# A fused decoder layer on eight cores: two weight sums move from GpSimd to VectorE, two softmax units are shifted on VectorE, and TensorE's order is changed

**Trace summary.** How to read it: one execution, slowest core, us unless ns; L and a number is a source line. 1 busy time by engine, 2 the same in 40 slices (tenths; PEclk the granted TensorE clock), 3 DMA queues, 4 the chain that set the end, 5 groups by cost and what they waited for, 6 DMA issues and landing times.

```text
span 106.4 us, 2572 instructions; the slowest of 8 cores (104.7 to 106.4 us)
## 1 busy us (share of the span) xinstructions
PE 92.4 (87%) x873; PEld 71.3 (67%) x873; DVE 79.1 (74%) x286; ACT 64.8 (61%) x180; POOL 53.9 (51%) x74
## 2 busy tenths in 40 slices
PE   5999979689996849999999999998987969888891
PEld 2367537466774649999999797875754738555590
DVE  1938974849989855983998499969489798897641
ACT  5029993798985213949910365978849958471230
POOL 7140599999999999999420059990000110300000
PEclk9999999999999995799999999999999999999999
DMA  2699999999994000000000000000000000000001
GB/s 76 125 267 232 300 283 333 328 316 339 325 294 156 9 3 6 0 0 0 0 6 0 0 3 0 0 6 0 0 6 0 0 3 0 6 0 0 0 0 52
DMA packets 5581, 9.24 MB, mean 87 GB/s; under 512 B 448, under 2 KB 4672, under 8 KB 5568
## 3 DMA queue, kind: packets, MB, share of 16 engines
q1 hardware_dynamic: 5568, 9.08, 29.3%
HBM read 8.95 MB, written 0.13 MB: 85 GB/s over the span
## 4 chain that ended last, share of the span: by engine, by line
PE 35%; POOL 23%; ACT 13%; DVE 10%; DMA 8%; issue 4%; SPq 3%; POOLq 0%; DVEq 0%; ACTq 0%
POOL spl L735 14%; PE bank L985 14%; DMA spl<-in_spline 8%; POOL spl L744 8%; ACT probs L320 6%; PE bank L996 5%; PE bank L298 4%; DVE bank L467 3%; ACT keys L356 3%; PE bank L177 2%; PE bank L1018 2%; PE bank L333 2%; ACT ctx_kan_u L511 1%; PE bank L1027 1%; PE bank L1022 1%
## 5 line engine op out<-in xcount | busy, mean ns | idle before, releaser
L735 POOL TENSOR_TENSOR spl<-spl,scaler 128x384 f32<-128x384 f32 x24 | 23.4, 998 | 4.1 <-DMA spl<-in_spline 4.1
L333 PE MATMUL bank<-first,probs 128*128 128x128 f32 x112 | 18.7, 286 | 2.2 <-ACT keys L356 1.4
L320 ACT ACTIVATE probs<-bank,cross_row_max 128x256 f32<-128x256 f32 x32 | 13.4, 494 | 6.7 <-DVE cross_row_max L467 6.6
L333 PEld LDWEIGHTS bank<-first,probs 128*128 128x128 f32 x112 | 12.4, 140 | 7.3 <-ACT keys L356 2.5
L350 DVE COPY keys<-bank 128x512 f32<-128x512 f32 x18 | 12.3, 687 | 3.8 <-PE bank L333 3.8
L177 PE MATMUL bank<-idle_in 128*128 128x512 bf16 x43 | 14.0, 447 | 1.2 <-DVE idle_in L1203 1.2
L467 DVE CUSTOM_DVE_ANT_0 bank<-bank,mask_q 128x256 f32<-128x256 f32 x32 | 12.5, 458 | 2.1 <-PE bank L298 2.1
L320 ACT ACTIVATE probs<-bank,self_row_max 128x128 f32<-128x128 f32 (+1 forms) x32 | 11.0, 453 | 0.9 <-DVE self_row_max L445 0.9
L985 PE MATMUL bank<-ctx_kan_planes,spl 128*128 128x128 f32 x64 | 9.5, 301 | 2.0 <-POOL spl L744 2.0
L538 POOL TENSOR_TENSOR ctx_kan_planes<-ctx_kan_planes,cross_o_feat 128x128 f32<-128x128 f32 x2 | 0.9, 456 | 19.0 <-ACT ctx_kan_planes L505 19.0
L985 PEld LDWEIGHTS bank<-ctx_kan_planes,spl 128*128 128x128 f32 x64 | 8.7, 214 | 2.5 <-DVE ctx_kan_planes L596 2.1
(11 more groups left out here) (148 smaller groups left out, 205.5 us busy)
## 6 DMA issues: line engine op xcount, KB each, us to landing
spl<-in_spline SPq DMA_DIRECT2D x12, 384.0 KB, 11.3
out_w<-in_out_w SPq DMA_DIRECT2D x1, 640.0 KB, 12.9
base<-in_base SPq DMA_DIRECT2D x1, 576.0 KB, 13.3
rope_c<-in_rope SPq DMA_DIRECT2D x1, 576.0 KB, 13.3
ffn_i<-in_ffn SPq DMA_DIRECT2D x1, 576.0 KB, 13.7
scaler<-in_scaler SPq DMA_DIRECT2D x1, 384.0 KB, 5.1
uniform<-in_uniform SPq DMA_DIRECT2D x1, 256.0 KB, 10.1
mask_q<-in_mask_q SPq DMA_DIRECT2D x1, 256.0 KB, 11.2
```

Source lines behind the costliest of these rows:

```text
L320: nc.scalar.activation(probs[u % len(probs)][:, at], self.score_bank(u)[:, at], ACT.Exp, bias=self.row_max[t][:, h:h + 1], scale=self.sign ...
L333: last = nc.tensor.transpose(o[:, c:c + P], probs[u % len(probs)][:, (n * nk + kt) * P:(n * nk + kt + 1) * P], ident)
L735: nc.gpsimd.tensor_tensor(dst, spl[:, r, c], scaler[:, r], ALU.mult).then_inc(done, 1)
```

**Old kernel.**

- median of 3 runs: 108.47 us
- the profiled execution: 108.2 us
- its span, slowest core: 106.4 us
- spans of the 8 cores: 104.7 to 106.4 us
- TensorE products busy: 92.4 us (87%)
- VectorE busy: 79.1 us (74%)
- ScalarE busy: 64.8 us (61%)
- GpSimd busy: 53.9 us (51%)

**Reference program.**

```python
x = x + self_attention(layernorm(x))
x = x + cross_attention(layernorm(x), ctx, ctx)
x = x + ffn(layernorm(x))              # silu(gate) * up, 384 hidden

def self_attention(x):
    q, k = split(x @ qk_w + qk_b); v = x @ v_w
    attn = softmax(causal(q k^T / sqrt(8)))
    new = resid_gain * attn + skip_gain * eye - centre_gain * uniform
    return (new @ v) @ cproj_w

def kan_linear(x, base_w, spline_w, scaler):
    # 8 cubic B-splines of every input feature
    return silu(x) @ base_w.T + bases(x) @ (spline_w * scaler).T

def cross_attention(q, k, v):
    qkv = kan_linear(concat(q, k, v), ...)     # 384 -> 384
    q, k = rope(queries), rope(keys)
    return kan_linear(softmax(q k^T / sqrt(8) + mask) @ values, ...)
```

**Patch.** VectorE, and not GpSimd, adds the scaled blocks of the first two planes. The scalers of blocks 1 and 2 come in two transfers, the second behind the first spline transfer. For self score units 2 and 3, VectorE adds the negated maxima to the bank in place, and ScalarE then takes the exponential of all 512 columns in one instruction. The copy of unit 11 moves from VectorE to ScalarE. TensorE issues two idle products (`warm_up`) after each of the first three turns, its idle operand shrinks from 512 to 128 columns read four times, and the last two context planes for q and k come behind the flip, the first value products and the projection of tile 1.

```diff
-        idle_in = sb("idle_in", [P, 512], BF16)
+        idle_in = sb("idle_in", [P, P], BF16)
...
         def warm_up(pe, n, bank, start=True):
             for _ in range(n):
-                nc.tensor.matmul(bank[:], idle_in[:, 0:P], idle_in[:], start=start, stop=True, skip_group_check=True)
+                nc.tensor.matmul(bank[:].rearrange("p (n q) -> p n q", n=4), idle_in[:], idle_in[:].unsqueeze(1).broadcast_to([P, 4, P]), start=start, stop=True, skip_group_check=True)
...
+            def dve_shift(self, dve, u):
+                t, g, ls, nk = self.units[u]
+                h = g * HL + ls[0]
+                dve.wait_ge(self.s_max, u + 1)
+                o = self.score_bank(u)[:].rearrange("p (n k) -> p n k", n=len(ls))
+                nc.vector.tensor_tensor(o, o, self.row_max[t][:, h:h + len(ls)].unsqueeze(2).broadcast_to([P, len(ls), nk * P]),
+                                        ALU.add).then_inc(s_shifted, 1)
+
+            def act_exp_shifted(self, act, u, shifted):
+                act.wait_ge(s_shifted, shifted)
+                nc.scalar.activation(probs[u % len(probs)][:], self.score_bank(u)[:], ACT.Exp).then_inc(self.e_done, len(self.units[u][2]))
...
-                sp.dma_start(scaler[:, 1:3], a["scaler"][:, 1:3]).then_inc(ld["scaler"], 16)
+                sp.dma_start(scaler[:, 1], a["scaler"][:, 1]).then_inc(ld["scaler"], 16)
                 load_splines(1, 0)
+                sp.dma_start(scaler[:, 2], a["scaler"][:, 2]).then_inc(ld["scaler_v"], 16)
...
                 for i, c in enumerate(PLANE_ORDER):
                     scale(1, c, kan_w(1, c), ctx_scaled)
+                    if i == 0:
+                        pool.wait_ge(ld["scaler_v"], 16)
                     scale(2, c, spl[:, 2, c], ctx_v_scaled)
-                    pool.wait_ge(ctx_scaled, i + 1)
-                    pool.wait_ge(ctx_v_scaled, i + 1)
-                    nc.gpsimd.tensor_tensor(kan_w(1, c), kan_w(1, c), spl[:, 2, c], ALU.add).then_inc(kan_w_ready[1], 1)
+                    if i >= 2:
+                        pool.wait_ge(ctx_scaled, i + 1)
+                        pool.wait_ge(ctx_v_scaled, i + 1)
+                        nc.gpsimd.tensor_tensor(kan_w(1, c), kan_w(1, c), spl[:, 2, c], ALU.add).then_inc(kan_w_ready[1], 1)
...
                 self_att.act_exp(act, 0)
                 values_out()
-                for u in range(1, 4):
-                    self_att.act_exp(act, u)
+                self_att.act_exp(act, 1)
+                for u in (2, 3):
+                    self_att.act_exp_shifted(act, u, u - 1)
...
                 self_att.act_exp(act, 11)
                 self_att.act_out(act, 10)
+                self_att.act_out(act, 11)
                 self_att.act_values(act, 1, 0)
...
                 for u in range(3):
                     self_att.pe_turn(pe, u)
+                    warm_up(pe, 2, banks[5])
                 self_att.pe_scores(pe, 4, 5, 6, 7)
...
                 kan_qk(ctx_kan, 1, 0, range(5, 7))
                 self_att.pe_turn_out(pe, 1)
+                kan_values(ctx_kan, 1, 0, range(0, 2))
+                self_att.pe_flip(pe, 1)
+                kan_values(ctx_kan, 1, 0, range(2, 4))
+                project_out(1)
                 kan_qk(ctx_kan, 1, 0, range(7, 9))
-                self_att.pe_flip(pe, 1)
-                kan_values(ctx_kan, 1, 0, range(0, 2))
-                project_out(1)
-                kan_values(ctx_kan, 1, 0, range(2, 4))
                 norm2.pe(pe, 0)
...
+                def first_sums():
+                    for i, c in enumerate(PLANE_ORDER[:2]):
+                        dve.wait_ge(ctx_scaled, i + 1)
+                        dve.wait_ge(ctx_v_scaled, i + 1)
+                        nc.vector.tensor_tensor(kan_w(1, c), kan_w(1, c), spl[:, 2, c], ALU.add).then_inc(first_kan_w_ready, 1)
...
                 for u in range(4):
                     self_att.dve_max(dve, u)
+                for u in (2, 3):
+                    self_att.dve_shift(dve, u)
                 self_att.dve_out(dve, 0)
                 centre()
                 self_att.dve_out(dve, 1)
                 self_att.dve_out(dve, 2)
+                first_sums()
                 self_att.dve_max(dve, 4)
...
                 ctx_kan.dve_planes(dve, 0, 1)
-                self_att.dve_out(dve, 11)
                 norm2.dve_steps(dve, 0, range(0, 2))
```

More of the change, by code:

```diff
@@ L157, in build @@
         ffn_w = sb("ffn_w", [P, 3, FT * P])
-        ld = {n: sem("ld_" + n) for n in ("x", "first", "qk_w", "masks", "attn", "uniform", "ctx", "scaler", "scaler_x", "base",
+        ld = {n: sem("ld_" + n) for n in ("x", "first", "qk_w", "masks", "attn", "uniform", "ctx", "scaler", "scaler_v", "scaler_x", "base",
                                           "rope", "mask_q", "out", "ffn")}
@@ L168, in build @@
         base_summed = sem("base_summed")
+        first_kan_w_ready = sem("first_kan_w_ready")
         kan_w_ready = [sem(f"kan_w_ready{n}") for n in range(2)]
@@ L416, in act_flip_out @@
                 nc.scalar.activation(self.o_feat[:, t], bank[:, c:c + P], ACT.Copy).then_inc(self.flipped_out.sem, 1)
+        s_shifted = sem("s_shifted")
         q_by_dve, q_by_act = sem("q_by_dve"), sem("q_by_act")
@@ L616, in build @@
                                  1.0, [*banks[0:3], banks[6]], banks[3:5], banks[5], banks[2], [banks[5], banks[3]], [(banks[5], 0), (banks[5], 0)],
-                                 (6, 10), (x2_added.sem, 1))
+                                 (6, 10, 11), (x2_added.sem, 1))
         cross = CrossAttention("cross", by_lanes(0) + by_lanes(1),
@@ L976, in project_out, with weights_wait @@
                     nc.tensor.matmul(proj_place[t], self_att.o_feat[:, t], w_proj, start=False, stop=True).then_inc(self_proj.sem, 1)
+                def weights_wait(w, i):
+                    if w and i < 2:
+                        pe.wait_ge(first_kan_w_ready, i + 1)
+                    else:
+                        pe.wait_ge(kan_w_ready[w], i - 1 if w else i + 1)
                 def kan_qk(source, w, t, steps, sides=range(2)):
@@ L982, in kan_qk @@
                         source.pe_wait(pe, t, i)
-                        pe.wait_ge(kan_w_ready[w], i + 1)
+                        weights_wait(w, i)
                         for n in sides:
```

**After the run.** Slower: a run takes 0.73% more time than it did.

The changed kernel took 109.12 us (median of 20 runs) against 108.56 us for the kernel before (20 runs); the ratio is 1.0073, with an interval of 1.0046 to 1.01. All times given for a kernel are medians of all its runs, while the ratios leave out those in a second, slower state of the chip, so a ratio can differ from that of the medians, by up to 0.5% here.

A forecast was written before the change was run, and what follows sets the result against it. GpSimd's context weights, then TensorE, full from 38.76 to 59 us, were taken as the bound. 108.47 - 2.0 (wait) - 0.5 (clock) gave about 106.0 us, 105.9 with the earlier norm; range 104.5 to 107.4.

The forecast's parts named there:

- Two sums less on GpSimd, so the last context weight is ready near 36.5 us: GpSimd's cross attention context weights: two of eight sums removed, 1.00 us each plus 0.09 issue; ready near 36.5, not 38.62.
- TensorE's wait of 2.0 us for the last context weights: TensorE idles until 38.76 us for GpSimd's last context weights; the whole 2.0 us was counted as gone.
- TensorE is full to 59 us: After the wait ending at 38.76 us, TensorE was taken as busy without a break to 59 us.
- Without the wait most of the fall of TensorE's clock goes, worth 0.5 us: Clock of 0.71 and 0.72 in 39 to 45 us: up to 1.7 us per affected core, 0.5 for the slowest.
- Two shifts and two sums on VectorE: Added in front: shifts near 0.68 us each, sums near 0.5 each, mostly fitting VectorE's idle time; counted as nothing.
- the way I named to the other side: Shifts and idle products make later self attention turns 2.5 us late, projection becomes the wait: 108.9 us; slower 0.09.
- The six idle products of TensorE between the first turns: Added idle products, about 0.4 us a pair, lie where TensorE waits; counted as nothing.

The follow-up runs named there:

- both edits: Changed kernel with base weights issued ahead of the last four spline transfers, and three output weight products moved behind the four gated activations; 105.23 us, ratio 0.968.

**Why the prediction of a gain was wrong.**

The prediction was 105.9 us with a chance of 0.86 of faster; the kernel took 109.12 us, 0.7% slower than before. The main cause: GpSimd, relieved of two sums, reaches the base weights of the cross attention before their transfer has landed, waits for them 0.9 to 3.2 us, and its later chain, which ends in the gated context (`silu`) that TensorE waits for, therefore ends no earlier. With the base weights' transfer ahead of four spline transfers, and the gated activations ahead of three products on the output weights, the otherwise unchanged new kernel took 105.23 us (ratio 0.968 to the kernel before, 0.961 to 0.975). The missing gain, and some more, was in those two places.

- **Two sums less on GpSimd, so the last context weight is ready near 36.5 us: this step failed.** It was ready at 37.6 to 39.6 us, against 37.6 to 38.8 us before. I summed GpSimd's chain from 12.84 us by its own durations and did not ask when its inputs land. The base weights' issue to landing took 12.5 to 13.8 us in the kernel before, so they were there at 22.9 to 24.0 us, and GpSimd started on them at 23.1 to 24.3 us, at most 0.9 us later. On one core (core 6) a wait of 0.3 us for them stood in the rows already. Its 2.1 us of relief lie ahead of that point. After the change it waits there 0.9 to 3.2 us on every core, and the base sum starts at 23.76 us on average against 23.80. The transfer was also issued a little later, at 10.78 to 11.50 us against 10.22 to 10.81, with one more scaler transfer ahead of it, and landed 0.2 us later on average; no run undoes that part. With the sums put back on GpSimd the kernel was only about 0.7 us slower still (ratio 1.0142), where a real relief of 2.1 us would have shown as 2.1.
- **TensorE's wait of 2.0 us for the last context weights, at 38.76 us, counted as gone: gone in part, and it bought nothing.** After the change the wait is not among those listed on four cores, 0.3 to 0.4 us on two and 1.8 us on the two whose base weights came last. But where TensorE ran on, it came to the gated context too early and waited there, 1.3 to 2.2 us. I followed the path behind the wait on TensorE alone and stopped at "TensorE is full to 59 us". The timeline of the kernel before had the next limit. On six cores TensorE used the gated context 0.04 to 0.06 us after GpSimd had it ready, so an earlier TensorE could gain nothing; on the slowest core it came at 50.80 us to a tile ready at 49.70, a slack of 1.1 us that only that core and core 7 had, behind their fallen clock. Moving three output weight products of 1.4 us from ahead of the gated activations to behind them gave 106.99 us by itself. That TensorE came early was not the work of the two sums: with them put back on GpSimd it still waited 2.1 to 2.2 us for the gated context on all eight cores. The rest of the change, most likely the new order of TensorE's products, brings that; no run undoes the order alone.
- **Without the wait most of the fall of TensorE's clock goes, worth 0.5 us: failed, and as far as the cores tell this is why the time is higher and not just unchanged.** The stretch of idle TensorE did not go away; it moved to 48 to 51 us (busy 0.81 of 3 us on the slowest core), and the clock fell behind it, to 0.50 to 0.64 in 51 to 54 us, on five of eight cores: those whose wait for the gated context was 2.1 us or more, while the three with 1.3 to 1.6 us kept it. In other kernels of this case some cores kept their clock behind a wait of 2.2 us and one lost it behind 1.5 us, so a long wait goes with a fall but does not always bring one. Before, three cores fell at 14 to 20 us and two at 38 to 44 us. TensorE's waits took most of that in: on the first three the wait for the last context weights was at most 0.5 us, on the others 1.5 to 2.4, and the last two came only 1.0 to 1.1 us late to the gated context. Over the timed runs of the kernel before, cores with a fall took 105.7 us (median) and those at full clock 105.5. After the change it is 106.6 against 105.25 us, so a fall costs 1.35 us where it cost 0.2; part of that is that a core whose base weights come late also waits longer and falls more often. Measured from the base sum to the end, which takes that part out, it is 82.9 to 83.3 us with a fall and 81.8 to 81.9 without, so 1.0 to 1.5 us more. The slowest core was one with a fall in all 18 runs of the changed kernel that the comparison uses, and in 17 of 19 of the kernel before. The full-clock cores are 0.25 us shorter than before, but in the profiled execution they are the ones whose base sum started early (23.05 to 23.25 us), and from there to the end they gained nothing. No run takes the fall away and leaves all else, so its share in the 0.7% is an inference from these cores. That TensorE's clock is one of two levels, 1.2 or 2.4 GHz, with the lower one behind an idle stretch, is also what the Trainium skill says ("TensorE: Matmul & The Clock Gate", What's actually happening); a stretch at 0.50 is all at the lower level, and the idle stretch stands ahead of it in the rows, so the trace agrees.
- **Two shifts and two sums on VectorE, counted as nothing since they fit its idle time: right for the time, with the sums mis-sized.** The two shifts took 1.29 us on the slowest core, near the 1.36 that were counted. The two sums took 2.29 us there, 1.02 to 1.35 each and not 0.5; over the eight cores one took 0.57 to 1.35. Still the self attention was not late: the masks of its last units began at 22.96 us on the slowest core, 23.36 us before. Without the shifts the kernel took 109.52 us, within the noise of 109.12. So the way I named to the other side (a late self attention, 108.9 us) came near the measured time by another road than the one taken.
- **The six idle products of TensorE between the first turns cost nothing: not contradicted.** Without them the kernel took 109.50 us, ratio 1.0044 (0.9993 to 1.0095).

**What to carry to other kernels.**

Before counting work taken off an engine, look for the next wait in its order that has just stopped showing: a transfer that lands as the engine arrives has no row among the waits of most cores, and it takes the gain. Do the same behind the wait that goes: for each thing that the relieved engine uses later, compare when it is ready with when it is used, and take the smallest slack as the upper bound. Do this on several cores: here the slowest core showed a slack of 1.1 us and six others none. An idle stretch that moves to just ahead of a TensorE-bound stage can cost more than its length, since the clock can fall there; here such a core took 1.0 to 1.5 us more from the base sum to the end.

**What the runs showed of the hardware.**

- A 128x384 sum on VectorE with both inputs in SBUF took 1.02 and 1.35 us beside a busy GpSimd (core 6 of the changed kernel), and one of GpSimd's scalings took 1.26 us in the kernel with both edits, where one mostly takes about 1.00. With both edits, on core 0, both sums took 0.55 us each, from 16.4 us on, and GpSimd was idle from 16.32 to 17.25 us, waiting for a spline transfer: through the first sum and most of the second. The Trainium skill says that such a VectorE instruction and a GpSimd one that reads SBUF keep each other out ("SBUF — State Buffer", Who interferes with whom). The rows fit that. By "VectorE: DVE Perf Modes" of the Trainium skill (the section on the TRN2 errata), which gives (N + 151) / 0.96 ns for such a sum, it would be an estimated 0.56 us alone; the 0.55 us agree.
- The landing of the same transfer spread over 2 us between cores of one execution (22.95 to 24.97 us after the change), with issues at 10.78 to 11.50 us. The two slowest cores are the two whose transfer came last.
- Putting one transfer of 576 KB ahead of four of 384 KB left GpSimd without any wait for a spline transfer after 20 us, on all cores of both kernels that had the edit. So the order of the issues could be changed here at no cost that the waits show.
